# Four triangle layers: tiles of x loaded ahead of the parameters, a sigmoid at each stage's head, and a spread moved to GpSimd

## What was changed

Layer 0's parameters are loaded behind the first two pieces of x; the pieces have 8, 12, 12, 8, 4 and 4 tiles; VectorE prepares the parameters behind the statistics of the first 32 tiles. A sigmoid of one column is issued on ScalarE at the head of each phase_a, before it waits for the group norm. In layer 1's phase_b2 GpSimd, not ScalarE, writes rb, in each step ahead of the residual add. spread(n, s) in the other layers stays on ScalarE.

```diff
--- before.py
+++ after.py
@@ -35,7 +35,8 @@
 RING = 4
 TURNS = TILES // RING
 PAIRS = RING // 2
-PIECES = 6
+X_PIECES = (0, 8, 20, 32, 40, 44, 48)
+PIECES = len(X_PIECES) - 1
 EARLY = 8
 SUBS = ROWS * TILES
 GROUP = 4
@@ -291,10 +292,11 @@
                     sp.dma_start(mask_k8[:, :], mask3_k).then_inc(params_loaded, 16)
                     sp.dma_start(mask_row8[:, :], mask3_row).then_inc(params_loaded, 16)
 
-            load_params(0)
             for q in range(PIECES):
-                tiles = slice(q * TILES // PIECES, (q + 1) * TILES // PIECES)
+                tiles = slice(X_PIECES[q], X_PIECES[q + 1])
                 sp.dma_start(x_all[:, tiles, :], x_in.rearrange("t p f -> p t f")[:, tiles, :]).then_inc(x_loaded[q], 16)
+                if q == 1:
+                    load_params(0)
 
             def phase_a(l):
                 src, used = x_src(l), (a_z if HAS_LN[l] else a_xn)
@@ -703,6 +705,9 @@
             def phase_a(l):
                 base = l * TILES
                 ln = HAS_LN[l]
+
+                act.wait_ge(consts_ready, 1)
+                nc.scalar.activation(root_table[:, :], eps_col[:, :], ACT.Sigmoid)
                 act.wait_ge(gn_dve, 7 * (l + 1))
                 act.wait_ge(params_ready, l + 1)
 
@@ -804,6 +809,8 @@
                                          bias=eps_col[:, :]).then_inc(b2_std, 1)
 
                 def spread(n, s):
+                    if l == 1:
+                        return
                     act.wait_ge(b2_rstd, base + n + 1)
                     slot_free(act, b2_bc, base + n - 1)
                     nc.scalar.activation(rb[:, s % 2, :].rearrange("p (a c) -> p a c", c=C),
@@ -1114,12 +1121,12 @@
                 if l + 1 < LAYERS:
                     statistics(TILES - 1, RING - 1)
 
-            params_shift(0)
-            params_scaled(0)
-
             for q in range(PIECES):
                 dve.wait_ge(x_loaded[q], 16)
-                with dve.Fori(q * TURNS // PIECES, (q + 1) * TURNS // PIECES) as i:
+                if q == 3:
+                    params_shift(0)
+                    params_scaled(0)
+                with dve.Fori(X_PIECES[q] // RING, X_PIECES[q + 1] // RING) as i:
                     for s in range(RING):
                         n = i * RING + s
                         nc.vector.bn_stats(stats[:, n, :], x_all[:, n, :]).then_inc(stats_done, 1)
@@ -1196,12 +1203,26 @@
                     nc.gpsimd.tensor_tensor(new_ring[:, s, :], val[:, s % 2, :], residual_slot(l, n), ALU.add)\
                         .then_inc(b2_new, 1)
 
+                def spread(n, s):
+                    pool.wait_ge(b2_rstd, base + n + 1)
+                    slot_free(pool, b2_bc, base + n - 1)
+                    nc.gpsimd.tensor_tensor(rb[:, s % 2, :].rearrange("p (a c) -> p a c", c=C),
+                                            rstd[:, s % 2, :].rearrange("p (a o) -> p a o", o=1)
+                                            .broadcast_to([P, 2 * CHUNKS, C]),
+                                            one_col[:, :].rearrange("p (a o) -> p a o", o=1)
+                                            .broadcast_to([P, 2 * CHUNKS, C]), ALU.mult).then_inc(b2_rb, 1)
+
                 def step(n, i, s, ahead):
+                    if l == 1 and ahead >= 2:
+                        spread(n + 2, (s + 2) % RING)
                     if not GATE_FIRST[l]:
                         residual(n, i, s)
                     elif ahead >= 1:
                         gated(n + 1, i + (s + 1) // RING, (s + 1) % RING)
 
+                if l == 1:
+                    spread(0, 0)
+                    spread(1, 1)
                 if GATE_FIRST[l]:
                     gated(0, 0, 0)
                 else:
```

## The program it belongs to

```
xn   = layernorm(group_norm(x))          # layer 3 has no layernorm here
left, right = (xn @ W) * sigmoid(xn @ Wg)   # masked in layers 0, 1, 3
gate = sigmoid(xn @ Wog)
t    = einsum("bikd,bjkd->bijd", left, right)   # layers 2, 3: "bkjd,bkid"
x    = x + (layernorm(t) * gate) @ Wout   # layers 1, 3: (layernorm(t) @ Wout) * gate
```

## The kernel as it stood

| what | us |
|---|---|
| median of three runs | 1529.07 (1520.78 to 1530.68) |
| profiled execution, its time | 1531.67 |
| its span | 1529.5 |
| busy: TensorE / VectorE / ScalarE / GpSimd | 1282.1 / 1041.8 / 962.0 / 543.4 |
| ScalarE's table loads, nine of 1.283 each | 11.5 |
| stretch 686 to 777 (layer 1's phase_b2), busy: TensorE / VectorE / ScalarE / GpSimd, of 91.0 | 90.06 / 88.18 / 89.29 / 44.67 |
| in that stretch, start of one sq to the next on ScalarE (697.10, 699.13) | 2.03 |
| in that stretch, VectorE's five operations for one tile without idle (719.59 to 721.57) | 1.98 |
| in that stretch, from the start of rb to the start of ve behind it on ScalarE (697.47 to 697.88) | 0.41 |

### Profiler output for the unedited kernel

One profiled execution on the slowest core, in us unless ns is written; L12 is line 12 of the kernel. 1 busy time (PEld: TensorE's weight loads), 2 busy tenths in 40 slices (PEclk: granted clock), 3 DMA queues, 4 the chain that ended last, 5 costly groups with the idle time before them and its releaser, 6 DMA issues. The chain is left out here.

```text
span 1529.5 us, 43851 instructions
## 1 busy us (share of the span) xinstructions
PE 1282.1 (84%) x12950; PEld 765.9 (50%) x12950; DVE 1041.8 (68%) x2976; ACT 962.0 (63%) x2093; POOL 543.4 (36%) x490
## 2 busy tenths in 40 slices
PE   0899998787789998989941999999789677799898
PEld 0455554444345455755521666667455333367455
DVE  7577774299789996219950788831499788821587
ACT  0577774489577774129940888831599688822575
POOL 0455551055456563005530666610156200000355
PEclk9899999899899999999975899999899899999999
DMA  8011113467533332896667333359689444369798
GB/s 275 27 52 46 51 51 111 114 202 225 169 101 103 106 115 72 254 286 177 195 152 188 103 115 113 108 174 300 180 262 278 154 141 138 129 185 307 212 291 258
DMA packets 206501, 249.31 MB, mean 163 GB/s; under 512 B 29024, under 2 KB 196320, under 8 KB 206432
## 3 DMA queue, kind: packets, MB, share of 16 engines
q1 hardware_dynamic: 206432, 248.42, 53.1%
HBM read 139.83 MB, written 108.53 MB: 162 GB/s over the span
## 5 line engine op out<-in xcount | busy, mean ns | idle before, releaser
L989 DVE SCALAR_TENSOR_TENSOR lr<-ps,mask,act_out 128x128 f32 (+5 forms) x1152 | 276.3, 310 | 61.7 <-ACT act_out L739 55.6
L1153 POOL TENSOR_TENSOR rstd<-ve,half_col 128x6 f32<-128x6 f32 x144 | 190.2, 1321 | 259.1 <-DVE ve L962 225.4
L511 PE MATMUL ps<-w_parts,val 64*128 64x256 bf16 (+1 forms) x2112 | 222.6, 304 | 47.4 <-DVE lr L989 41.9
L1196 POOL TENSOR_TENSOR new_ring<-val,lr 128x384 f32<-128x384 f32 x96 | 103.4, 1078 | 409.5 <-issue 325.0
L1186 POOL TENSOR_TENSOR val<-act_out,gate_ring 128x384 f32<-128x384 f32 x96 | 118.4, 1233 | 247.2 <-ACT act_out L817 231.1
L739 ACT ACTIVATE act_out<-ps 128x384 f32<-128x384 f32 x384 | 174.9, 481 | 34.2 <-PE ps L511 16.7
L783 ACT ACTIVATE in_ring<-ps 128x768 f32<-128x768 f32 (+1 forms) x64 | 51.8, 810 | 184.0 <-PE ps L579 161.9
L511 PEld LDWEIGHTS ps<-w_parts,val 64*128 64x128 bf16 (+1 forms) x2112 | 90.5, 111 | 133.3 <-DVE lr L989 94.7
L1085 DVE TENSOR_TENSOR sq_low<-sq 128x384 bf16<-128x384 f32 x192 | 120.1, 625 | 52.9 <-ACT sq L796 52.8
L621 PE MATMUL ps<-in_ring,k 128*128 128x384 f32 x288 | 134.5, 555 | 20.1 <-DMA in_ring<-t_scratch 19.7
L715 ACT ACTIVATE cen<-ps,gn 128x384 f32<-128x384 f32 x144 | 83.6, 581 | 104.1 <-PE ps L466 101.5
(11 more groups left out here) (101 smaller groups left out, 2574.8 us busy)
## 6 DMA issues: line engine op xcount, KB each, us to landing
gate_scratch<-gate_ring SPq DMA_DIRECT2D x192, 192.0 KB, 2.2
gate_ring<-gate_scratch SPq DMA_DIRECT2D x96, 384.0 KB, 3.7
in_ring<-x_scratch SPq DMA_DIRECT2D x144, 192.0 KB, 2.4
lr<-x_scratch SPq DMA_DIRECT2D x72, 384.0 KB, 4.5
in_ring<-t_scratch SPq DMA_DIRECT2D x144, 192.0 KB, 3.3
x_scratch<-new_ring SPq DMA_DIRECT2D x48, 384.0 KB, 2.9
t_scratch<-in_ring SPq DMA_DIRECT2D x48, 384.0 KB, 3.4
lr<-x SPq DMA_DIRECT2D x6, 1536.0 KB, 15.3
```

The lines of the kernel that those rows point to most:

```text
L511: mm = nc.tensor.matmul(banks[h][:, :, 0:P], moving(x, s)[half(h), N * r:N * r + P], proj_weights(w, h)[:, 0:2 * P], start=start, stop=sto ...
L989: ins = nc.vector.scalar_tensor_tensor(out5[:, h, lo // 2:hi // 2, :, m], ps[:, 4 + 2 * r + h, lo:hi].rearrange("p (a e) -> p a e", e=2), ...
L1153: nc.gpsimd.tensor_tensor(rstd[:, s % 2, :], ve[:, s % 2, :], half_col[:, :], ALU.pow)\
```

## Measured

Change in run time: +0.77%.

The changed kernel takes 1537.64 us (1534.05 to 1542.57), the kernel before 1526.57 us (1520.78 to 1530.68), seven runs each. The ratio is 1.0077, interval 1.0052 to 1.0103, so the change costs 8 to 16 us. The two profiled executions are closer together than the medians (1534.05 against 1531.67 us), so the stages are compared one by one, not the spans.

What follows compares the result with a forecast made beforehand. VectorE was taken to bound the head, table loads only the first centring, and a two-tile loop through GpSimd layer 1's last stage. 1529 + 4.5 - 1.3 + 6 = 1538 us; predicted 1537, range 1526 to 1545.

Steps and rivals of the forecast that it cites:

- Layer 1's last stage: Layer 1's phase_b2: removing ScalarE's 0.42 us gains at most 2 us; GpSimd's loop sets 2.15 us per tile, plus 6 us.
- The whole: Whole kernel: 1529 + 4.5 - 1.3 + 6 = 1538 us; predicted 1537, range 1526 to 1545.
- The head: Kernel start: VectorE's 32 statistics end near 28.5 us, parameter work 5.7 follows, 16 tiles end near 41.5; plus 4.5 us.
- The tables: ScalarE's table loads: the one ahead of the first centring gives minus 1.3 us, layer 1's first gate nothing.
- the loop: Layer 1's last stage: val, residual add, spread, transposes, xn, statistics, val take 4.46 us over two tiles, 2.2 per tile.
- the allowance for overlap: Layer 1's last stage: some of the loop's 2.2 us per tile overlaps, so 2.15 is taken.

## Afterwards

### Why the prediction was right, and where it missed

The main cause of the loss is two places. Layer 1's last stage (phase_b2) grew by 6.84 us (118.82 to 125.66), because GpSimd's spread stands in a loop with the residual add. And the first group norm's aggregate, which closes the statistics of x, came 5.55 us later (36.82 to 42.37), because VectorE's parameter work now stands behind its waits for x. The early sigmoid gave 1.3 us back. The medians differ by 11.07 us (1526.57 to 1537.64; ratio 1.0077, 1.0052 to 1.0103). The three terms add up to 11.1 us, but that closeness is no proof: the two profiles they are read from end only 2.8 us apart, as other stages ran shorter in the one of the change, and 36.82 was an early aggregate. With the spread alone moved the kernel took 1.0050 of the time before (1.0033 to 1.0068), with the head alone changed 1.0060 (1.0040 to 1.0080), so both places are shown by runs of their own.

- The whole. Forecast: 1537 us. Its sum, 1529 for the three runs of the kernel before, plus 4.5, less 1.3, plus 6, is 1538.2. Measured: 1537.64. The base was 2.5 us high, since seven runs of the kernel before have a median of 1526.57, and the two losses were about 1 us too small each by the profiles (5.55 and 6.84). These errors cancel in the time, so the agreement to 1 us is partly luck.
- The head. VectorE takes the statistics of x's 48 tiles at 0.47 us each, as far as they have landed. Forecast: tile 8 landed at 7.5 us, 20 at 14, 32 at 23, the last statistic at 41.5. Measured: VectorE starts on the pieces that these tiles close at 8.46, 14.74 and 23.48 and ends at 42.37. The parameters that tile 32 queues behind were put at 1 MB; by the sizes in the profile's list of loads they are 0.8 MB. The mechanism holds: with the head alone changed the aggregate came at 42.21 us, and with the parameter work moved into the wait for tile 32 it came at 39.15 and the kernel took 1526.71 us (one run). The term that was mis-sized is the base: 36.82 us came from one profile, and four other executions of the same head have 38.31 to 39.60. By those the head costs 2.6 to 4.1 us, by the one profile 5.4 to 5.6, and the forecast was 4.5. With the head alone changed the kernel took 6 us more at least, which is more than the markers show; where the rest came from is open.
- The tables. ScalarE loads a table of functions when it changes from square roots to sigmoids; a sigmoid issued early moves that load off the path. Forecast: minus 1.3 us at the very first load, nothing at layer 1's. Measured: the first centring follows its aggregate in 7.19 us instead of 8.48, which is 1.29, the 1.283 us of one load. At layer 1 the load vanished and the gate came no sooner, 16.52 us behind the aggregate. That is within the 15.77 to 16.73 of the seven executions that keep the load. The gate waits for TensorE's product, which took 1.14 us at a granted clock of 0.50 (424 to 426 us, the 1.2 GHz level) and 0.66 us before, at 1.00 (422 to 424, the 2.4 GHz level). The Trainium skill, page ScalarE: Activation LUTs, section What ACT_TABLE_LOAD costs, gives a switch of tables about 1.28 us for the load and 1.38 us for a drain. Here the trace agrees on the load; the drain does not show in the 1.29 us that the path got back, and the measurement decides.
- Layer 1's last stage. Forecast: no gain, as VectorE's own 1.98 us per tile stands close behind ScalarE's 2.03, and a loop of 4.46 us over two tiles: val (VectorE's gated product), GpSimd's residual add, its spread, TensorE's transposes, VectorE's xn (the product that needs them), statistics, val. Some of it was thought to overlap, so 2.15 us per tile were taken, plus 6 us. Measured: 4.45 us in one turn of the loop (724.02 to 728.47), 2.185 us per tile on average (2.035 before), plus 6.84 us. So the loop is right and the allowance for overlap was a little too large. With the spread alone moved the stage took 125.08 us. Within the loop the spread took 0.83 us and not the 0.91 that was put in, and the gaps around the transposes were 0.12 and 0.13 us instead of 0.03 and 0.07.
- Where the 0.15 us per tile sit. VectorE's step from the reciprocal to xn, where it waits for the transposes, grew by 0.111 us (0.134 to 0.245), and xn by 0.02, as an xn that had to wait takes 0.558 us instead of 0.516, before the change too. The step behind sq_low (VectorE's subtraction with both inputs in SBUF) grew by 0.02, since it was longer in 10 of 40 tiles, where GpSimd was still at work on the spread as it started. But in all of those 10 tiles xn started 0.30 us after the reciprocal, where 0.10 is the least: VectorE had to wait for the transposes anyway. So the loop accounts for the whole loss, and contention with GpSimd shows in this kernel without setting its pace.
- What contention does once the loop is gone. With GpSimd writing a spread that nothing reads, while ScalarE kept the real one, the stage took 119.81 us (one run), 0.5 to 1.0 more than in three executions with that stage unchanged. VectorE then had no wait left and needed 2.06 us per tile, with sq_low at 0.62 us instead of 0.55. In that alignment the move would have gained nothing even without the loop, as the stage had 2.04 before. With the statistics taken out of the loop the wait was gone (0.09 us from reciprocal to xn) but the stage fell only to 122.88 us. With the spread a tile further ahead the wait was gone too, and the stage rose to 136.71 us. There the add came later and was half done when sq_low started, so that sq_low took 0.98 us; 0.43 us more per tile is 21 us over 48 tiles, against the 17.9 that the stage grew.
- What is shown and what is not. That the loop makes the wait is shown by both kernels that open it, and the trace of the change has the wait in every tile where sq_low is longer. That the loss would go with the loop is not shown: each kernel that opened it moved sq_low and val against GpSimd's work and paid there. A kernel with the loop open and no collision was not tried, nor one with the early sigmoids alone.

### What to carry to other kernels

Before work moves to an idle engine, follow the order of instructions on that engine and add up the loop that the moved one joins, from start to start, divided by the number of tiles it spans; an engine with half its time free can still be the slow one. Ask also what the engine next in line needs by itself, as that caps the gain: here VectorE's 1.98 us against the stage's 2.04, 0.06 us per tile. An instruction that became longer costs nothing if its engine still waits behind it, so look at the next wait before giving it a share of the loss. At a kernel's head, put an engine's unrelated work where it would wait for data anyway, and take the base from several executions, as one first marker spread over 2.8 us.

### What the runs showed of the hardware

- A VectorE subtraction of 128x384 with both inputs in SBUF (sq_low) and GpSimd's instructions lengthened each other where they overlapped: the one that started second became longer, and by more the longer the other still had to run. sq_low took 0.55 us when no GpSimd instruction was running at its start (all 35 of the kernel before, window 700 to 770 us), 0.62 with 0.2 us of a spread left, 0.94 with 0.5 us of a residual add left and 1.02 with 0.6 (the spread a tile further ahead). The add took 1.00 us when it started with 0.1 us of sq_low left, 1.06 to 1.07 with 0.2, and 1.14 with 0.3 (the unread spread, and the statistics moved early). VectorE instructions with one input in PSUM stayed at 0.51 and 0.59 us beside the same add.
- The product of xn took 0.56 us when VectorE had waited ahead of it, and 0.51 to 0.52 when it had not, in the kernels before and after alike.
- The first aggregate of one and the same head came at 36.82 to 39.60 us in five executions. VectorE started on the parameters at 6.57 us in the earliest and at 6.51 to 7.52 in the four others, and behind the parameter work it waited 0.64 to 1.77 us for x in those four, and in the earliest not at all.
